# Two graph layers in one kernel: layer norm on PSUM sums, the low part on GpSimd, small loads between the layers, and another order on ScalarE

## The diff under test

The norm's statistics come from an aggregating instruction in place of separate steps; each Newton step is a fused multiply for each tile, with its result in PSUM (`y2v`, the last 4 columns of `to_cols`), and one combining step. In layer 0 the sum that is normalised stays in PSUM (`to_rows`). `x1_lo` is made on GpSimd, which also squares 3/4 of a half in place of 5/8. SyncE issues the weights, biases and the diagonal after layer 0's loads and not ahead of them. ScalarE does the ReLU one half earlier, the copy of layer 1's sums ahead of the first piece, and the last high part after it. The first three halves are transposed at other places, and ScalarE's first loads are issued by quarters. The biases' broadcast moves to layer 1's first chunk. The lists of ScalarE, VectorE and GpSimd are written out for all chunks; TensorE's keeps its loop.

```diff
@@ constants
-LN_STEPS = 5 + 3 * NEWTON
+LN_STEPS = 4 + 2 * NEWTON
-    SQ_POOL = HB * CH * 5 // 8
+    SQ_POOL = HB * CH * 3 // 4
-    EARLY = 3
+    EARLY = [("turn", 5), ("turn", 7), ("rhs", 5)]
+        y2v = to_cols[:, CH - TILES:CH]
@@ GpSimd
+            def low_part(chunk):
+                rows = rows_of(0, chunk)
+                pool.wait_ge(hi_ready, chunk[0] + 1)
+                nc.gpsimd.tensor_tensor(rows_at(x1_lo, rows), rows_at(x_rows, rows), rows_at(x1_hi, rows).bitcast(f32),
+                                        ALU.subtract).then_inc(lo_ready, 1)
+
             def layer0(chunk, before):
                 for h in range(HPC):
                     part = flat(a_cols, h % HSLOTS)[:, 0:SQ_POOL]
                     pool.wait_ge(turned[0], chunk[0] * HPC + h + 1)
                     nc.gpsimd.tensor_tensor(part, part, part, ALU.mult).then_inc(squared_pool, 1)
-
-            chunks(pool, layer0)
+                if before:
+                    low_part(before)
+
+            each_chunk(layer0)
+            low_part(LAST)
@@ SyncE
             for s in range(PIECES):
                 load_piece((0, 0), s)
+
+            def layer0(chunk, before):
+                if chunk is LAST:
+                    return
+                rows = rows_of(0, next_of(chunk))
+                for s in range(PIECES):
+                    sp.wait_ge(turned[0], HPC * chunk[0] + HALVES * (s + 1))
+                    load_piece(rows, s)
+
+            each_chunk(layer0)
 
             for k, b in enumerate((node_b, edge_b, b_gcn)):
                 sp.dma_start(b_row[:, k, :], b.rearrange("(a f) -> a f", a=1)).then_inc(wl1_loaded, 16)
...
-            def layer0(chunk, before):
...
-            each_chunk(layer0)
-
@@ ScalarE
-                    if g in (1, 3, 6):
-                        load_piece((0, 0), 1 + (1, 3, 6).index(g))
+                    if 0 < g < GROUPS - 1:
+                        load_quarter((0, 0), (g + 1) // 2, ACT_QUARTERS[(g + 1) % 2])
...
-                    if h == 3 and before:
+                    if h == 2 and before:
                         relu_out(before)
...
-                    if h == HPC - 1 and before:
+                    if h == 7 and before:
                         high_part(before)
...
-            chunks(act, layer0)
+            each_chunk(layer0)
             relu_out(LAST)
 
             def layer1(chunk, before):
                 c = chunk[0]
                 for s in range(PIECES):
-                    if s == 1 and before:
+                    if s == 0 and before:
                         keep_sums(before)
-                    if s == 0 and not before:
+                    if s == 1 and not before:
                         high_part(LAST)
...
-            chunks(act, layer1)
+            each_chunk(layer1)
@@ VectorE: the norm
-                v, y, t, m = var[:, 0:tiles], root[:, 0:tiles], tmp[:, 0:tiles], mean[:, 0:tiles]
...
+                v, h, r = var[:, 0:tiles], minus_half[:, 0:tiles], rstd[:, 0:tiles]
+
+                def stats():
                     for k in range(tiles):
                         ins = nc.vector.bn_stats(bn[:, k, :], src(k))
...
+                    ins.then_inc(ln_step, 1)
+
+                def root():
+                    waited(ln_step, base + 1)
+                    for k in range(tiles):
+                        ins = nc.vector.bn_aggr(mean_var[:, k, :], bn[:, k, :])
+                    ins.then_inc(ln_step, 1)
+                    waited(ln_step, base + 2)
+                    nc.vector.tensor_scalar(h, mean_var[:, 0:tiles, 1], EPS, -0.5, ALU.add, ALU.mult)
+                    nc.vector.tensor_scalar(v, mean_var[:, 0:tiles, 1], EPS, None, ALU.add).then_inc(ln_step, 1)
+                    waited(ln_step, base + 3)
+                    nc.vector.tensor_scalar(r.bitcast(i32), v.bitcast(i32), -0.5, float(RSQRT_SEED), ALU.mult, ALU.add)\
+                        .then_inc(ln_step, 1)
                     for n in range(NEWTON):
...
+                        waited(ln_step, base + 4 + 2 * n)
+                        for k in range(tiles):
+                            ins = nc.vector.tensor_scalar(y2v[:, k:k + 1], r[:, k:k + 1], r[:, k:k + 1], h[:, k:k + 1],
+                                                          ALU.mult, ALU.mult)
+                        ins.then_inc(ln_step, 1)
+                        waited(ln_step, base + 5 + 2 * n)
+                        nc.vector.scalar_tensor_tensor(out=r, in0=y2v[:, 0:tiles], scalar=1.5, in1=r,
+                                                       op0=ALU.add, op1=ALU.mult).then_inc(ln_step, 1)
...
             def norm0(chunk, part):
                 c = chunk[0]
...
+                rows = rows_at(x_rows, rows_of(0, chunk))
+                if part == 0:
+
+                    dve.wait_ge(rows_ready, c + 1)
+                    nc.vector.tensor_tensor(to_rows[:], to_rows[:], rows, ALU.add).then_inc(y_ready, 1)
+                    dve.wait_ge(y_ready, c + 1)
+                norm(LN_STEPS * c, lambda k: to_rows[:, k, :], lambda k: rows[:, k, :], TILES,
+                     dve.wait_ge)[part]()
 
             def layer0(chunk, before):
-                for h in range(0 if before else EARLY, HPC):
+                for h in range(0 if before else len(EARLY), HPC):
                     turn(0, chunk[0], h)
...
+                    if h in (4, 5, 6) and before:
+                        norm0(before, h - 4)
+
+            each_chunk(layer0)
...
@@ VectorE: layer 1 (biases(chunk) now adds bias and x before the products are there)
-                    if h >= 5 and before:
+                    if not before:
+                        if h in (3, 4, 5):
+                            norm0(LAST, h - 3)
+                        if h == 7:
+                            dve.wait_ge(bias_staged, 1)
+                            nc.vector.tensor_copy(bias_bc[:], stage[0][:, 0:2 * F].rearrange("p (k f) -> p k f", f=F))\
+                                .then_inc(bias_ready, 1)
+                            dve.wait_ge(bias_ready, 1)
+                    elif h == 4:
+                        biases(before)
+                    elif h in (5, 6, 7):
                         norm1(before, h - 5)
 
-            chunks(dve, layer1)
+            each_chunk(layer1)
@@ TensorE
                 if not is_first(c):
-                    pe.wait_ge(y_ready, c)
+                    pe.wait_ge(normed, c)
...
+                pe.wait_ge(normed, CHUNKS)
                 pe.wait_ge(y_ready, CHUNKS + c)
                 weigh(to_rows, 0, TILES)
@@ TensorE: first_chunk of layer 1 (these products stood at the head of layer 0's last chunk)
                     last.then_inc(half_used[1], 1)
+                    if h == 1:
+                        pe.wait_ge(wl1_loaded, 16 * (5 + PIECES * QUARTERS))
+                        nc.tensor.matmul(stage[0][:, 0:F], ones[0:1, :], b_row[:, 0, :], start=True, stop=False)
+                        nc.tensor.matmul(stage[0][:, 0:F], ones[0:1, :], b_row[:, 1, :], start=False, stop=True)
+                        nc.tensor.matmul(stage[0][:, F:2 * F], ones[0:1, :], b_row[:, 2, :], start=True, stop=True)\
+                            .then_inc(bias_staged, 1)
```

More of the change, by code:

```diff
@@ L102, in build @@
         bn = sb("bn", [P, TILES, 6])
-        mean = sb("mean", [P, TILES])
+        mean_var = sb("mean_var", [P, TILES, 2])
         var = sb("var", [P, TILES])
-        root = sb("root", [P, TILES])
-        tmp = sb("tmp", [P, TILES])
+        rstd = sb("rstd", [P, TILES])
+        minus_half = sb("minus_half", [P, TILES])
         signs = sb("signs", [P, CHUNKS * PIECES])
@@ L434, in load_x, with load_quarter @@
                     act.dma_start(x_of(g, q), x_in(g, q)).then_inc(x_loaded[g], 16)
+            def load_quarter(rows, s, q):
+                act.dma_start(quarter_of(s, q), quarter_in(rows, s, q)).then_inc(a_loaded[s], 16)
             def load_piece(rows, s):
                 for q in ACT_QUARTERS:
-                    act.dma_start(quarter_of(s, q), quarter_in(rows, s, q)).then_inc(a_loaded[s], 16)
+                    load_quarter(rows, s, q)
             load_x(0)
@@ L552, in _ @@
                     continue
-                if kind == "rhs" and g in (4, 5, 7):
-                    turn(0, 0, (4, 5, 7).index(g))
+                if (kind, g) in EARLY:
+                    turn(0, 0, EARLY.index((kind, g)))
                 dve.wait_ge(staged, n + 1)
@@ L560, in _, with norm @@
                                           bank_of(n).rearrange("p (b f) -> p b f", f=F)).then_inc(stage_dve, 1)
-            def norm(base, src, dst, tiles):
-                v, y, t, m = var[:, 0:tiles], root[:, 0:tiles], tmp[:, 0:tiles], mean[:, 0:tiles]
[L567 to L573, removed]
+            def norm(base, src, dst, tiles, waited):
+                v, h, r = var[:, 0:tiles], minus_half[:, 0:tiles], rstd[:, 0:tiles]
+                def stats():
@@ L574, in variance @@
                     for k in range(tiles):
```

(38 more changed lines are left out.)

## The computation

```python
# x: (4096, 128) f32, adj: (4096, 4096) f32, about 0.2% nonzero and the diagonal, never negative
def layer0(h, adj, W_proj, b_proj, W_gcn, b_gcn):
    sim = tanh(adj * adj)
    filt = sim * (adj > 0)
    vals, idx = top_k(filt, 350)            # per row; entries past the nonzeros are dropped
    new_adj = zeros_like(filt).at[rows, idx].set(where(keep, vals, 0))
    h2 = tanh(h @ W_proj + b_proj)
    return relu(new_adj @ (h2 @ W_gcn) + b_gcn)

def layer1(feats, adj, node_w, node_b, edge_w, edge_b):
    pos = (adj > 0) @ feats
    neg = (adj < 0) @ feats
    node = concat([pos, neg], axis=1) @ node_w + node_b * diagonal(adj)[:, None]
    edge = (adj @ feats) @ edge_w + edge_b * diagonal(adj)[:, None]
    return node + edge

x = layernorm(x + layer0(x, adj, ...))      # (x - mean) / sqrt(var + 1e-5), rows of 128
x = layernorm(x + layer1(x, adj, ...))
```

## The kernel as it stood

| | before |
|---|---|
| median of 3 runs | 688.18 us |
| the profiled execution's own time | 687.82 us |
| its span in the trace | 685.5 us |
| TensorE busy (PE) | 615.3 us, 90% |
| VectorE busy (DVE) | 509.2 us, 74% |
| ScalarE busy (ACT) | 431.8 us, 63% |
| GpSimd busy (POOL) | 148.8 us, 22% |
| granted TensorE clock, whole span | 0.974 |
| products of layer 0, first to last | 28.39 to about 310.6 us |
| products of layer 1, start | 310.59 us |
| TensorE busy, each 40 us from 400 to 640 us | 40.00 us |
| TensorE's wait before the half at 273.28 us (chunk 7, first half) | 0.92 us |
| GpSimd's square of 5/8 of a half, mean | 2325 ns |
| bytes moved, by slices of 17.1 us, slices 4 to 16 | 196, 259, 284, 283, 194, 258, 239, 287, 194, 254, 242, 281, 220 GB/s |
| mean of 100 to 260 us | 239 to 264 GB/s |

### Its profile

How to read it: one execution, slowest core, us unless ns; L and a number is a source line. 1 busy time by engine, 2 the same in 40 slices (tenths; PEclk the granted TensorE clock), 3 DMA queues, 4 the chain that set the end, 5 groups by cost and what they waited for, 6 DMA issues and landing times.

```text
span 685.5 us, 6394 instructions
## 1 busy us (share of the span) xinstructions
PE 615.3 (90%) x1952; PEld 342.7 (50%) x1952; DVE 509.2 (74%) x698; ACT 431.8 (63%) x293; POOL 148.8 (22%) x71
## 2 busy tenths in 40 slices
PE   6893787979797979899996999999999999999994
PEld 4541333434343434345554556565565655657993
DVE  2751787888788888889972977869779778696744
ACT  2680758585848585852886677575866758567640
POOL 0450646464646464640000000000000000000000
PEclk9998799999999999999998999999999999999998
DMA  9999999799979998200699777697785967875000
GB/s 257 347 204 196 259 284 283 194 258 239 287 194 254 242 281 220 65 0 0 173 247 235 197 191 201 154 229 194 199 214 142 250 161 195 218 186 139 1 15 17
DMA packets 141113, 130.62 MB, mean 191 GB/s; under 512 B 9379, under 2 KB 141094, under 8 KB 141094
## 3 DMA queue, kind: packets, MB, share of 16 engines
q1 hardware_dynamic: 75270, 66.35, 38.9%
q10 hardware_dynamic: 65824, 64.04, 36.4%
HBM read 128.27 MB, written 2.10 MB: 190 GB/s over the span
## 4 chain that ended last, share of the span: by engine, by line
PE 50%; issue 18%; POOL 15%; DVE 7%; ACT 7%; ACTq 1%; DMA 1%; POOLq 0%; DVEq 0%
PE acc L914 26%; POOL a_cols L337 15%; PE stage L916 8%; PE stage L915 7%; DVE a_cols L547 3%; PE acc L905 3%; ACT a_rows L511 3%; ACT a_rows L508 2%; PE stage L914 2%; PE to_rows L924 1%; PE to_rows L925 1%; DVE x_rows L601 1%; ACT a_cols L492 1%; DVE root L596 1%; PE stage L867 1%
## 5 line engine op out<-in xcount | busy, mean ns | idle before, releaser
L547 DVE STREAM_TRANSPOSE a_cols<-a_rows 128x2048 f32<-128x2048 f32 x128 | 293.2, 2302 | 101.4 <-PE stage L916 54.6
L905 PE MATMUL acc<-a_cols,rhs 128*128 128x512 f32 x512 | 231.6, 609 | 34.5 <-ACT a_cols L492 34.5
L914 PE MATMUL acc<-a_cols,x_rows 128*128 128x512 f32 (+1 forms) x512 | 248.3, 566 | 0.0
L915 PE MATMUL stage<-masks,x_hi 128*128 128x512 f32 (+1 forms) x288 | 208.5, 724 | 0.0
L337 POOL TENSOR_TENSOR a_cols<-a_cols 128x1280 f32<-128x1280 f32 x64 | 148.0, 2325 | 155.6 <-DVE a_cols L547 155.6
L905 PEld LDWEIGHTS acc<-a_cols,rhs 128*128 128x128 f32 x512 | 97.9, 195 | 161.9 <-issue 115.4
L508 ACT ACTIVATE a_rows<-a_rows 128x4096 f32<-128x4096 f32 x32 | 116.0, 3624 | 89.1 <-DVE a_cols L547 85.8
L492 ACT ACTIVATE a_cols<-a_cols 128x2048 f32<-128x2048 f32 x64 | 122.4, 1912 | 34.1 <-POOL a_cols L337 32.6
L511 ACT ACTIVATE a_rows<-a_rows 128x4096 f32<-128x4096 f32 x32 | 115.9, 3623 | 2.9
L916 PE MATMUL stage<-masks,x_lo 128*128 128x512 f32 (+1 forms) x288 | 106.7, 370 | 0.0
L914 PEld LDWEIGHTS acc<-a_cols,x_rows 128*128 128x128 f32 x512 | 94.3, 190 | 20.0 <-issue 0.5
(11 more groups left out here) (85 smaller groups left out, 214.3 us busy)
## 6 DMA issues: line engine op xcount, KB each, us to landing
a_rows<-in_adj_dram SPq DMA_DIRECT2D x120, 512.0 KB, 9.2
a_rows<-in_adj_dram ACTq DMA_DIRECT2D x120, 512.0 KB, 9.9
out_dram<-n_rows SPq DMA_DIRECT2D x28, 64.0 KB, 8.7
x_rows<-in_x_dram ACTq DMA_DIRECT2D x8, 128.0 KB, 5.2
x_rows<-in_x_dram SPq DMA_DIRECT2D x8, 128.0 KB, 4.2
diag<-in_adj_dram SPq DMA_DIRECT2D x16, 1.0 KB
out_dram<-n_rows SPq DMA_DIRECT2D x8, 32.0 KB, 1.6
w_pne<-n_L_gnn_node_weight_dram SPq DMA_DIRECT2D x1, 128.0 KB
```

The lines of the kernel that those rows point to most:

```text
L547: nc.vector.transpose(half_out(hs), half_in(s, h % HALVES)).then_inc(turned[layer], 1)
L905: last = nc.tensor.matmul(acc[parity][:], rhs[:, b, :], a_cols[:, h % HSLOTS, k, :], start=(b == 0), stop=(b == BLOCKS - 1))
L914: nc.tensor.matmul(sums, x_rows[:, b, :], cols, start=(b == 0), stop=(b == BLOCKS - 1))
L915: nc.tensor.matmul(sums_m, x1_hi[:, b, :], mask, start=(b == 0), stop=False)
```

## Timing with the edit

The kernel now needs 6.5% less time.

The changed kernel takes 645.81 us, the median of 4 runs (644.75 to 647.72), against 688.38 us before (687.14 to 690.06). The ratio is 0.9347, with a 95% interval of 0.9316 to 0.9378: 42.6 us less. That lies inside the forecast range of 627 to 660 us, 6 us above the forecast of 640.

What follows compares the result with a forecast made beforehand. TensorE should bound both layers, with layer 0 leaving it waiting. Terms of 17 + 29 + 6.5 + 1, about 53 us, less some 5 us for transfers, gave a likeliest time of 640 us, range 627 to 660 us.

Steps and rivals of the forecast that it cites:

- The gap at the start: Layer 0's start: the wait behind SyncE's diagonal loads (TensorE 14.8 us) closes, with some 2 us of lower clock; 17 us.
- The steady chunk: Layer 0's later chunks: TensorE waits and slowed products cost about 39 us over seven chunks; 29 us expected back.
- GpSimd's share: Layer 0: GpSimd's squares grow from 2.33 us to about 2.8 us, still under 3.46 us a half.
- the three quarters: Layer 0's later chunks: the part of about 39 us of waits and slowed products expected back, 29 us.
- PSUM reads: Layer 0's norm: reading PSUM, with x_lo on GpSimd and the earlier ReLU, addresses the waits; 29 us for all.
- The transfers: Layer 0's loads: 28.2 us a chunk asks 297 GB/s, queues carried 283 to 284; some 5 us taken off.
- The slower case: Transfers hold layer 0 at 34 us a chunk, moved diagonal loads stall layer 1 about 20 us; 694 us; slower: 0.04.
- the wait of 6.7 us: Between layer 1's first two chunks: it goes, as ScalarE copies the sums before its long passes; 6.5 us.
- the tail: End of the kernel: shorter norms give about 1 us.
- the second term: The tail's part of the forecast: shorter norms give about 1 us.

## Review

### Why the prediction was right, and where a step of it missed

**The main cause.** The 42.6 us come from TensorE's waits in layer 0 and one in layer 1. The two largest parts are the order of SyncE's queue, 14.8 us net before chunk 0's sums are transposed, and the shorter chunks of layer 0, 19.2 us. With only the diagonal, weights and biases issued first again, the changed kernel took 660.6 us in place of 645.8, and in the kernel before the same move, with the products of the biases moved along, gained 21 us (690.4 to 669.5). A middle chunk fell from 34.31 to 30.76 us; over the seven chunks TensorE's waits fell from 31.0 to 15.9 us, which is 15 of the 19.2 us. Three parts carry that, and each is needed: with the old norm back the kernel took 665.7 us, with the ReLU one half later 661.4, with x_lo on VectorE 661.1, and with all three 678.7. Any one of them put back alone made the chunk 33.6 to 34.3 us again, nearly the 34.31 of before. All of this was measured beside the larger GpSimd squares; what each part is worth beside the smaller ones was not measured.

**The gap at the start.** The prediction put 17 us on it: a wait of 14.8 us and products slowed behind it. That was right in kind and size, by the 14.8 us that the putting back cost and the 21 us of the move alone. It missed a cost beside it: the first transpose, moved up in VectorE's list, waits 6.1 us for its piece, and the products start 4.4 us later than before. From the first product to chunk 0's transposes of sums the time fell by 19.2 us (50.1 to 31.0), and the late start leaves 14.8 of them. Part of it comes back in the clock: before, the first eight halves took 29.4 us with a granted clock of 0.63 at their start, and now they run at 1.00 from the first. With the first three transposes at their old places the kernel took 642.2 us, likely 2 to 4 us less, but its intervals overlap with the changed kernel's.

**The steady chunk.** The prediction took three quarters of 39 us of waits and slowed products, 29 us, less 5 us for transfers; the trace shows 19.2 us. The mechanism held: a wait of TensorE costs more than itself. A half alone behind a wait takes 3.70 us in place of 3.46, and that is not the clock, which is granted at 1.00 there. The clock costs more where it falls: with a second wait in each chunk (x_lo on VectorE) a half took 5.40 us at a granted clock of 0.68, and over 100 to 220 us the granted clock was 0.97 in the kernel before, 0.96 with the old norm or with x_lo on VectorE, and 1.00 in the changed kernel. The size missed, by the step that follows.

**GpSimd's share, the step that failed.** The prediction let the squares grow from 2.33 to 2.8 us as harmless, "still under 3.46 us", the time of a half on TensorE. They did grow to 2.75 us, and that cost 9.4 us: with 5/8 in place of 3/4 the kernel takes 636.4 us and the chunk 29.56. Its seven chunks take 205.0 us, 28.4 less than before, where the three quarters stood for 29: the larger squares are nearly the whole shortfall of that term. Comparing the duration with TensorE's was the wrong test, since the square is also in the way of VectorE: one of the norm's small steps from SBUF to SBUF, begun while a square runs, ends only with the square. Not every VectorE instruction does: transposes (2.31 us) and the statistics of the norm, 0.87 us for a chunk's four, kept their times beside squares, though they read and write SBUF too. The stalled step took 2.55 us with squares of 2.75 and 2.13 us with squares of 2.33; both differ by 0.42 us. The same step takes 0.17 us in layer 1, where GpSimd is idle. The stall is half of what the squares cost in TensorE's waits: its wait in the chunk fell by 0.85 us with the shorter squares, 0.42 for the stall, and as much again because the square itself stands between a transpose and its tanh.

The Trainium skill, "SBUF — State Buffer", section "SBUF: two separate sides", calls the read and write ports that VectorE and GpSimd share "an exclusive lock, not a bandwidth split", held for a whole instruction; beside a GpSimd step that reads SBUF, VectorE wants them for steps with two SBUF inputs or in a two-port mode. The trace agrees with that rule: 2.55 us beside a square, ending 0.02 us after it, against 0.17 us with GpSimd idle, and 3.50 us for the four scaling steps that read SBUF against 1.33 us for those that read PSUM.

**The new norm.** The prediction counted PSUM reads among the reasons in one phrase. With the old norm put back alone the kernel took 665.7 us, 20 more. The gain is not in the middle part, which takes 6.3 us with its stall where the old one takes 3.7 us with its own in the kernel before. All three parts of a chunk's norm take VectorE 9.3 us, against 9.5 before; but beside the larger squares the old norm takes 11.4 us, with three stalled places (1.33, 2.60 and 3.50 us) in place of one (2.55 us). That the fewer stalls are the reason is read from these rows: no run took the fused steps and the operands in PSUM apart.

**The transfers.** The prediction took off 5 us because 28.2 us a chunk would ask 297 GB/s. There was no such limit: the queues moved 336 to 346 GB/s over three slices at the start, a chunk of 29.56 us asks 284 GB/s and got it, and VectorE waited for transfers once in the changed kernel, 6.1 us for the first piece. The slower case, in which transfers hold the chunk at 34 us and TensorE stalls 20 us for the moved loads, did not come: their issue took 12.7 us, ended at 253.5 us, and the products that need them ran at 287.8 us with no wait of note. It also held lengthened GpSimd steps against the change, without a price; they are the part of it that came true.

**Layer 1 and the tail.** For the wait of 6.7 us 6.5 were forecast, and 1 us for the tail, 7.5 together; the trace has 7.8. The sum is right and the second term is not: the last norm, from its statistics to the end of its scaling, takes 3.96 us before (676.51 to 680.47) and 3.97 us after (634.60 to 638.57). The last microsecond comes from the products behind the wait, which no longer run at the lower clock: the products with the weights took 3.6 us at a granted clock of 0.51 and take 1.8 us now, less 0.9 us for the products of the biases that moved into layer 1. The match of 7.5 and 7.8 is therefore luck in its second term. No run put layer 1's order back alone; this part is read from the two traces.

**The sum.** The forecast of 640 us was 6 us too low: some 5 us too much for the steady chunks (24 net of the transfers against 19.2) and 2 us too much for the start (17 against 14.8). That it came so near is luck in part: the steady chunks were 10 us too high before the 5 us for transfers, which cost nothing, took half of that away.

### What to carry to other kernels

A longer step on an engine with time to spare is not free when a neighbour's steps stall behind it or when it stands between two other engines' steps: look in the neighbour's rows for tiny steps that end with an instruction of that engine (2.55 us where the twin takes 0.16). Where engines feed each other through a few slots, price each wait of TensorE with the slower products behind it, and expect several small stalls to be needed or removed together: three of 15 to 20 us each made 33, not 51. Put many small transfers, such as a diagonal, behind the large ones that somebody waits for.

### What the runs showed of the hardware that was not expected

- VectorE's steps on 128x4 values in SBUF stall behind a running GpSimd square: 2.13 us with squares of 2.33 us and 2.55 us with squares of 2.75 us, against 0.17 us with GpSimd idle. VectorE's transposes of 128x2048 values, one SBUF input each, kept 2.31 us beside the same squares, and four statistics instructions on 128x128 values in SBUF kept 0.87 us.
- The 16 loads of the diagonal took SyncE 22.38 us to issue at the start, while the queues moved 243 GB/s, and 12.72 us at the end of layer 0, while they moved 142 GB/s.
- The adjacency's loads reached 336 to 346 GB/s over three slices of 16 us at the start, against 248 GB/s over 100 to 260 us in the kernel before.
- With waits of TensorE of 0.9, 1.8 and 2.2 us in each chunk the granted clock was 0.96 over 100 to 140 and over 180 to 220 us, and 1.00 over the 40 us behind each; with one of 2.03 and one of 0.24 us it was 1.00 from 100 to 250 us. Behind the second of two waits of 1.9 and 2.0 us a half took 5.40 us at a granted clock of 0.68; behind the first, the halves took 3.6 us at 1.00.
- The norm of two tiles, 21 instructions before and 18 after, took 3.96 and 3.97 us.
